# One fused addition a tile, seven PSUM banks handed out per operation, VectorE's small tiles in the eighth, and written-out engine lists

**Profile.** One profiled execution on the slowest core, in us unless ns is written; L12 is line 12 of the kernel. 1 busy time (PEld: TensorE's weight loads), 2 busy tenths in 40 slices (PEclk: granted clock), 3 DMA queues, 4 the chain that ended last, 5 costly groups with the idle time before them and its releaser, 6 DMA issues.

```text
span 247.7 us, 3799 instructions
## 1 busy us (share of the span) xinstructions
PE 210.5 (85%) x1252; PEld 173.6 (70%) x1252; DVE 208.8 (84%) x335; ACT 159.5 (64%) x258; POOL 178.1 (72%) x127
## 2 busy tenths in 40 slices
PE   0346998395999999999999999999999999479960
PEld 0235786153689896887898968878979678379950
DVE  3998499969869999599999998999999789945355
ACT  2695785386685645957898369678983750872540
POOL 1529567995765499966986899988869996853162
PEclk9999999979799999999999999999999999759995
DMA  7985000000000000000620200010002000200105
GB/s 230 266 258 169 1 0 3 0 1 0 0 3 0 1 3 1 0 3 0 165 91 0 85 0 0 0 67 18 3 0 85 0 3 0 85 0 33 56 0 169
DMA packets 10773, 11.12 MB, mean 45 GB/s; under 512 B 648, under 2 KB 10120, under 8 KB 10760
## 3 DMA queue, kind: packets, MB, share of 16 engines
q1 hardware_dynamic: 9488, 9.96, 12.7%
q10 hardware_dynamic: 1272, 0.99, 1.5%
HBM read 6.76 MB, written 4.19 MB: 44 GB/s over the span
## 4 chain that ended last, share of the span: by engine, by line
PE 43%; POOL 18%; issue 13%; DVE 12%; ACT 7%; DMA 3%; POOLq 1%; SPq 0%; DVEq 0%; ACTq 0%
PE slot L763 7%; PE slot L764 6%; PE slot L765 6%; POOL hy_rows L412 5%; POOL xc L404 4%; DVE xc L1004 4%; PE slot L759 4%; PE obank L857 4%; PE obank L864 4%; PE obank L856 4%; DMA rs<-L_attn_W_in 3%; POOL rs L463 2%; PE obank L763 2%; PE obank L764 2%; PE obank L765 2%
## 5 line engine op out<-in xcount | busy, mean ns | idle before, releaser
L763 PE MATMUL slot<-xn_hi,w_in_lo 128*128 128x512 f32 x128 | 53.6, 419 | 3.3 <-DVE xn_lo L993 2.0
L764 PE MATMUL slot<-xn_lo,w_in_hi 128*128 128x512 f32 x128 | 52.4, 409 | 0.0
L765 PE MATMUL slot<-xn_hi,w_in_hi 128*128 128x512 f32 x128 | 52.2, 408 | 0.0
L404 POOL TENSOR_TENSOR xc<-xc,tap 128x1021 f32<-128x1021 f32 x16 | 39.7, 2481 | 10.8 <-DVE xc L1004 10.5
L412 POOL TENSOR_TENSOR hy_rows<-hy_rows,sz 128x1024 f32<-128x1024 f32 x16 | 33.8, 2111 | 16.9 <-DVE hy_rows L1033 16.9
L1004 DVE SCALAR_TENSOR_TENSOR xc<-slot,cw,xc 128x1023 f32<-128x1023 f32 (+1 forms) x32 | 40.4, 1261 | 5.2 <-ACT tap L630 5.0
L1033 DVE TENSOR_TENSOR_SCAN hy_rows<-decay,xc 128x1024 f32<-128x1024 f32 x16 | 40.1, 2505 | 1.5 <-ACT xc L642 1.5
L763 PEld LDWEIGHTS slot<-xn_hi,w_in_lo 128*128 128x128 f32 x128 | 25.4, 198 | 11.6 <-DVE xn_lo L993 3.0
L857 PE MATMUL obank<-w_out_hi,y_hi 128*128 128x256 f32 x128 | 32.7, 287 | 0.0
L856 PE MATMUL obank<-w_out_lo,y_hi 128*128 128x256 f32 x128 | 32.6, 287 | 0.0
L765 PEld LDWEIGHTS slot<-xn_hi,w_in_hi 128*128 128x128 f32 x128 | 25.2, 197 | 6.2
(11 more groups left out here) (105 smaller groups left out, 496.3 us busy)
## 6 DMA issues: line engine op xcount, KB each, us to landing
y<-fx SPq DMA_DIRECT2D x7, 512.0 KB, 2.9
x_in<-L_attn_x SPq DMA_DIRECT2D x3, 1024.0 KB, 5.9
x_in<-L_attn_x SPq DMA_DIRECT2D x2, 512.0 KB, 4.3
rs<-L_attn_W_in SPq DMA_DIRECT2D x2, 512.0 KB, 9.5
fx<-L_attn_W_out SPq DMA_DIRECT2D x1, 512.0 KB, 12.4
y<-fx SPq DMA_DIRECT2D x2, 256.0 KB, 2.1
fx<-L_ffn_weight ACTq DMA_DIRECT2D x1, 256.0 KB, 5.3
xc<-L_attn_B_log ACTq DMA_DIRECT2D x1, 256.0 KB
```

The costliest lines, as they stand in the source:

```text
L404: pool.tensor_tensor(xc[:, c, TAPS - 1:], xc[:, c, TAPS - 1:], tap0[:, c % 2, 0:n], ALU.add).then_inc(conv_ready, 1)
L763: pe.matmul(dst, w_lo, m_hi, start=first, stop=False)
L764: pe.matmul(dst, w_hi, m_lo, start=False, stop=False)
L765: return pe.matmul(dst, w_hi, m_hi, start=False, stop=last)
```

**Starting point.**

| quantity | value |
|---|---|
| median of 3 runs | 248.0 us (247.46 to 248.4) |
| the profiled execution | 249.63 us, its span 247.7 us |
| TensorE matmul busy | 210.5 us (85%), 1252 instructions |
| VectorE busy | 208.8 us (84%), 335 instructions |
| ScalarE busy | 159.5 us (64%) |
| GpSimd busy | 178.1 us (72%) |
| second addition of a tile, L1071 | 32 times, mean 419 ns |
| GpSimd's low part of `W_out`, L486 | one, 128x1024, 2400 ns |
| last matmul ends | 239.1 us after the span's start |
| chain that ended last | PE 43%, POOL 18%, issue 13%, DVE 12%, ACT 7%, DMA 3% |

**Reference program.**

```python
xn = layernorm(x)                                  # no weight, no bias
# branch 1: a small state space block on xn
xi, z = split(xn @ W_in.T, 2)                      # 512 + 512 columns
xc = silu(causal_conv4(xi, conv_w) + conv_b)       # one filter per channel
s_C = (xc @ W_x.T)[..., 16:]
h[t] = 0.95 * h[t - 1] + xc[t]                     # scan over the 1024 tokens
y = h * (s_C @ exp(B_log).T) * silu(z)
r = xn + y @ W_out.T
attn = (r - mean(r)) * rsqrt(var(r) + 1e-5) * ln_g + ln_b
# branch 2: xn and weight are quantised to a 6-bit grid with one scale per 32 values, then multiplied
ffn = dequant(xn) @ dequant(weight).T + bias
out = x + attn + ffn
```

**Modification.**

- PSUM is one tile of seven banks (`work`), and each use in each batch is given its banks by a table (`X_AT`, `Z_AT`, `OUT_AT`, ...). The eighth bank (`cbank`) holds VectorE's decay constant, the moments `mv`, the block maxima `amax` and the inverse scales `sinv`, which were in SBUF.
- `x` and `xn` of a batch lie side by side in one SBUF tile (`rows`). `W_out` is centred once in the prologue (the mean over the output columns is taken off), so that the row's mean need not be summed, and one addition of 512 elements takes both halves of an output tile. The result goes to memory from `x`'s own rows; the fourth batch is loaded into the first one's place after the first one's stores.
- The second norm is then only a scaling; in the last batch VectorE does it together with the final addition.
- The step lists with their loop are replaced by one written-out list for each engine, with an order of its own. The low parts of `W_in` move from VectorE to GpSimd. An output tile is two operations on TensorE (`out_ffn`, `out_y`).

```diff
-YLO_POOL = (0, 1, 2,)
+YLO_DVE = frozenset({(0, 3), (1, 3), (2, 3), (3, 3), (3, 1)})
...
-        slot = [ps(f"slot{i}", [P, SEQ]) for i in range(3)]
-        obank = [ps(f"obank{i}", [P, 2 * DM]) for i in range(2)]
+        work = ps("work", [P, 7 * HALF])
+        cbank = ps("cbank", [P, 2 * DM])
+        nbn = NT * NBLK
+        decay = cbank[:, 0:1]
+        mv = cbank[:, nbn:nbn + 2 * NT].rearrange("p (t n) -> p t n", n=2)
+        amax = cbank[:, 2 * nbn:3 * nbn]
+        sinv = cbank[:, 3 * nbn:4 * nbn]
...
+        X_AT = [[5, 1, 3, 5], [5, 0, 5, 5], [5, 5, 0, 4], [5, 0, 3, 0]]
+        OUT_AT = [[4, 3, 2, 4, 2, 1, 4, 0], [6, 3, 0, 6, 4, 2, 6, 2], [2, 2, 4, 3, 2, 0, 6, 6], [4, 0, 5, 3, 6, 1, 3, 2]]
...
+                    if b == 0:
+                        sp.wait_ge(stored, 16 * (i + 1))
+                        sp.dma_start(x_of(XS)[:, tiles(i), :], x_tiles(XS, i * HT, HT)).then_inc(x3_loaded[i], 16)
...
             def take(b, t):
-                if t % HT == 0:
-
-                    wait(dve, stored[t // HT], 16 * (b + 1))
+
                 wait(dve, o_ready, NT * b + t + 1)
-
-                dve.scalar_tensor_tensor(rs[:, t, :], x_in[:, b % XS, t, :], rstd1[:, b % XS, t:t + 1],
-                                         obank[t % 2][:, 0:DM], ALU.mult, ALU.add,
-                                         accum_out=rsum[:, t:t + 1]).then_inc(r_done, 1)
-                dve.tensor_tensor(fx[:, t, :], obank[t % 2][:, DM:2 * DM], x_in[:, b % XS, t, :],
-                                  ALU.add).then_inc(obank_free, 1)
+                both = rows[:, b % XS, :, t, :]
+                dve.tensor_tensor(both, out_bank(b, t).rearrange("p (h d) -> p h d", h=2), both,
+                                  ALU.add).then_inc(taken, 1)
...
-            act.activation(nmu2[:, cols], rsum[:, cols], ACT.Copy, scale=-1.0 / DM).then_inc(nmu2_ready, 1)
...
+                for t in range(cols.start, cols.stop):
+                    ins = dve.scalar_tensor_tensor(x_of(b)[:, t, :], xn_of(b)[:, t, :], rstd2[:, t:t + 1],
+                                                   x_of(b)[:, t, :], ALU.mult, ALU.add)
+                ins.then_inc(out_ready, 1)
```

More of the change, by code:

```diff
@@ L208, in build @@
         nmr1_ready = sem("nmr1_ready")
-        rstd1_kept = sem("rstd1_kept")
         xn_ready = sem("xn_ready")
@@ new lines, in _ @@
+            dequantise(0, 0)
+            gate(0, 2)
+            centre_w_out()
+            y_low(0, 0)
+            gate(0, 3)
+            y_low(0, 1)
+            w_out_low()
+            y_low(0, 2)
+            conv_tap0(1, 0)
+            rstd_1(2, 0)
+            dequantise(0, 1)
+            conv_tap0(1, 1)
+            conv_tap0(1, 2)
+            rstd_1(2, 1)
+            gate(1, 0)
+            gate(1, 1)
+            gate(1, 2)
+            conv_tap0(1, 3)
+            dequantise(1, 0)
@@ new lines, in _ @@
+            rstd_2(0, 0)
+            scale_g(0, 0)
+            gate(1, 3)
+            y_low(1, 0)
+            conv_tap0(2, 0)
+            dequantise(1, 1)
+            y_low(1, 1)
+            y_low(1, 2)
+            conv_tap0(2, 1)
+            rstd_2(0, 1)
+            scale_g(0, 1)
+            conv_tap0(2, 2)
+            conv_tap0(2, 3)
+            rstd_1(3, 0)
+            gate(2, 0)
+            gate(2, 1)
+            dequantise(2, 0)
+            gate(2, 2)
+            rstd_1(3, 1)
@@ new lines, in _ @@
+            gate(2, 3)
+            scale_g(1, 0)
+            dequantise(2, 1)
+            y_low(2, 0)
+            y_low(2, 1)
+            y_low(2, 2)
+            rstd_2(1, 0)
+            scale_g(1, 1)
+            conv_tap0(3, 0)
+            conv_tap0(3, 1)
+            rstd_2(1, 1)
+            conv_tap0(3, 2)
+            gate(3, 0)
+            conv_tap0(3, 3)
+            dequantise(3, 0)
+            gate(3, 1)
+            scale_g(2, 0)
+            dequantise(3, 1)
+            y_low(3, 0)
@@ new lines, in _ @@
+            normalise(0, 0)
+            normalise(0, 1)
+            xn_high(0, 0)
+            w_in_high(0)
+            xn_high(0, 1)
+            b_exponential()
+            w_in_high(1)
+            tap_3(0, 0)
+            tap_0(0, 0)
+            mask_b()
+            tap_3(0, 1)
+            tap_0(0, 1)
+            w_x_high()
+            tap_3(0, 2)
+            tap_0(0, 2)
+            tap_3(0, 3)
+            silu_x(0, 0)
+            tap_0(0, 3)
+            silu_z(0, 0)
+            silu_x(0, 1)
@@ new lines, in _ @@
+            normalise(1, 0)
+            silu_x(0, 2)
+            silu_x(0, 3)
+            silu_z(0, 1)
+            s_high(0)
+            normalise(1, 1)
+            silu_z(0, 2)
+            y_high(0, 0)
+            silu_z(0, 3)
+            xn_high(1, 0)
+            xn_high(1, 1)
+            xd_high(0, 0)
+            w_out_high()
+            w_ffn_high()
+            y_high(0, 1)
+            tap_3(1, 0)
+            tap_0(1, 0)
+            y_high(0, 2)
+            tap_3(1, 1)
+            y_high(0, 3)
@@ new lines, in _ @@
+            tap_0(1, 1)
+            tap_3(1, 2)
+            tap_0(1, 2)
+            silu_x(1, 0)
+            normalise(2, 0)
+            silu_x(1, 1)
+            xd_high(0, 1)
+            square(0, 0)
+            silu_x(1, 2)
+            tap_3(1, 3)
+            square(0, 1)
+            silu_z(1, 0)
+            normalise(2, 1)
+            silu_z(1, 1)
+            tap_0(1, 3)
+            silu_z(1, 2)
+            square(0, 2)
+            xn_high(2, 0)
+            xn_high(2, 1)
+            silu_x(1, 3)
@@ new lines, in _ @@
+            square(0, 3)
+            silu_z(1, 3)
+            moments(0, 0)
+            s_high(1)
+            tap_3(2, 0)
+            square(0, 4)
+            tap_0(2, 0)
+            norm_2(0, 0)
+            y_high(1, 0)
+            tap_3(2, 1)
+            tap_0(2, 1)
+            xd_high(1, 0)
+            y_high(1, 1)
+            square(0, 5)
+            y_high(1, 2)
+            silu_x(2, 0)
+            tap_3(2, 2)
+            silu_z(2, 0)
+            tap_0(2, 2)
+            square(0, 6)
@@ new lines, in _ @@
+            square(0, 7)
+            y_high(1, 3)
+            moments(0, 1)
+            tap_3(2, 3)
+            tap_0(2, 3)
+            silu_x(2, 1)
+            square(1, 0)
+            xd_high(1, 1)
+            norm_2(0, 1)
+            silu_x(2, 2)
+            square(1, 1)
+            silu_x(2, 3)
+            square(1, 2)
+            normalise(3, 0)
+            silu_z(2, 1)
+            silu_z(2, 2)
+            square(1, 3)
+            s_high(2)
+            silu_z(2, 3)
+            square(1, 4)
@@ new lines, in _ @@
+            xn_high(3, 0)
+            normalise(3, 1)
+            square(1, 5)
+            xd_high(2, 0)
+            xn_high(3, 1)
+            y_high(2, 0)
+            y_high(2, 1)
+            xd_high(2, 1)
+            moments(1, 0)
+            square(1, 6)
+            y_high(2, 2)
+            y_high(2, 3)
+            square(1, 7)
+            tap_3(3, 0)
+            tap_0(3, 0)
+            moments(1, 1)
+            tap_3(3, 1)
+            tap_0(3, 1)
+            tap_3(3, 2)
+            tap_0(3, 2)
@@ new lines, in _ @@
+            silu_x(3, 0)
+            norm_2(1, 0)
+            tap_3(3, 3)
+            tap_0(3, 3)
+            silu_z(3, 0)
+            norm_2(1, 1)
+            silu_x(3, 1)
+            silu_x(3, 2)
+            silu_z(3, 1)
+            square(2, 0)
+            silu_x(3, 3)
+            square(2, 1)
+            s_high(3)
+            square(2, 2)
+            square(2, 3)
+            square(2, 4)
+            square(2, 5)
+            xd_high(3, 0)
+            y_high(3, 0)
+            square(2, 6)
@@ new lines, in _ @@
+            square(2, 7)
+            moments(2, 0)
+            silu_z(3, 2)
+            xd_high(3, 1)
+            y_high(3, 1)
+            silu_z(3, 3)
+            moments(2, 1)
+            y_high(3, 2)
+            y_high(3, 3)
+            norm_2(2, 0)
+            square(3, 0)
+            norm_2(2, 1)
+            square(3, 1)
+            square(3, 2)
+            square(3, 3)
+            moments(3, 0)
+            square(3, 4)
+            square(3, 5)
+            moments(3, 1)
+            square(3, 6)
@@ L825, in cb_product @@
                     wait(pe, s_lo_ready, b + 1)
-                    if first(b):
+                    if b == 0:
                         pe.wait_ge(b_ready, 1)
-                for part, s_part in enumerate((s_lo, s_hi)):
+                for i, s_part in enumerate((s_lo, s_hi)):
                     for g in range(2):
-                        rows = slice(HP * g, HP * (g + 1))
-                        mm = pe.matmul(slot[SLOT_CB[c]][:, half(g)], b_t[rows, c * P:(c + 1) * P], s_part[rows, :],
-                                       start=part == 0, stop=part == 1)
+                        part = slice(HP * g, HP * (g + 1))
```

(186 more changed lines are left out.)

958 lines of the change are left out of this document (478 added, 480 removed).

**Predicted.** TensorE was taken to bound the middle, leaving gains at the two ends: 248 - 3.5 (head) - 5 (VectorE relief) - 3 (drain) - 1.5 (end) = 235 us, range 228 to 243.

**After the run.** The edit saved 6.9% of the run time.

The changed kernel takes 231.5 us (median of 5, 229.9 to 234.75) against 248.0 us: the ratio is 0.9306, 95% interval 0.9252 to 0.9361, so it is 16.5 us faster. Ratios leave out executions more than 1.5% above the fastest one of the same kernel.

A forecast was written before the change was run, and what follows sets the result against it.

The forecast's parts named there:

- The small tiles in PSUM I take as neutral: VectorE's small tiles, moved to a PSUM bank: taken as neutral, with no term in the sum.
- The middle is bound by TensorE and nothing else can be won there: From 75 to 180 us TensorE is busy for 104.85 of 105.00 us; the change takes none of its work away.
- VectorE's single addition a tile gives 0.29 us a tile, and this relief fills 5 idle us: VectorE's output tiles: 9 us over 32 tiles saved, filling about 5 of 11 idle TensorE us at the two ends.
- The head gains 3.5 us, first product at about 17 us: Kernel start: the ScalarE copy goes first; GpSimd's low part of W_in ends last, at about 17 us; 3.5 us gained.
- The drain gains 3 us because quantised products run ahead of y: Last batch, 206 to 218 us: six of eight quantised products run before y is ready, filling the wait; about 3 us.
- The end, 1.5 us: After the last matmul (8.6 us before): one scaling, one multiplication and one GpSimd product go; 1.5 us.
- The rival, a fixed order in which one late operation stops its engine: Fourth batch's load waits for first's store, stalling VectorE's statistics; some 15 us TensorE idle gives 250 us; slower 0.06.

**Why the prediction was right in its number and wrong in its cause.**

The forecast was 235 us (228 to 243) and the time is 231.5 us. The main cause of the gain is one that the forecast had set aside: VectorE's small tiles, above all the scan's decay constant, were moved from SBUF to a PSUM bank, so that VectorE's operations no longer keep GpSimd's out, or wait for them. With these tiles put back into SBUF, and nothing else changed, the kernel took 246.5 us: 15.0 of the 16.5 us were gone. That the number came out near is luck: a part taken as worth nothing made up for terms that, without it, brought 2 us and not 13. What the tiles do is shown in the new order of work; in the old one they were not tried.

- **"The small tiles in PSUM I take as neutral": the step that failed.** It was put at 0 us without a reason, and access cost is indeed small: the shortest scan takes 2259 ns with its constant in SBUF and 2226 ns in PSUM. The cost lies in the holding: with the tiles in SBUF the new order's scan takes on average 3078 instead of 2273 ns, the quantisation 1757 instead of 1205, GpSimd's last tap 2531 instead of 2084 ns: 20 us more on VectorE and 23 us more on GpSimd, and TensorE starves in the middle (75 to 200 us), busy for 118.23 of 125 us instead of 123.82. The trace of before held the hint: the last tap had a mean of 2481 ns, although its median was 1998 ns; the longest took 3977 ns.
- **The middle is bound by TensorE and nothing else can be won there: right for the kernel before** (busy for 104.85 of 105.00 us), and it holds after (123.82 of 125 us). But it holds only while VectorE and GpSimd keep up; in the new order with SBUF tiles they do not.
- **VectorE's single addition a tile gives 0.29 us a tile, and this relief fills 5 idle us: mis-sized.** The listed durations overlap. A whole take lasted 0.83 us, not 0.97, and now lasts 0.68 us; with two instructions again VectorE's busy time rose by 2.1 us in all. Put on top of the small tiles in SBUF, the two instructions cost another 0.3%, under 1 us and within the noise; put into the changed kernel alone, its four times (230.8 to 237.0 us) decide nothing. The idle time of TensorE between first product and last matmul did fall by 5.4 us, where this relief and the drain were to fill 8. But with the single addition kept and the small tiles in SBUF it was 17.6 us, more than the 13.1 us before, so it is not the addition that brought it down.
- **The head gains 3.5 us, first product at about 17 us: right where the weight arrived in time** (16.8 to 16.9 us in three variants with this head), 19.66 us in the profiled execution, where the weight came late and one of its multiplications took 2.73 us, not 0.69, beside a GpSimd operation. What these 3 us are worth by themselves was not isolated.
- **The drain gains 3 us because quantised products run ahead of y: the mechanism is in the trace.** The 4.5 us of TensorE's idle time there are gone, and the granted clock stays full (0.74 before, from 206 to 222 us). Both nearly hold with the small tiles in SBUF too (TensorE busy for 35.48 of its last 36.80 us, clock 1.00), as does the earlier first product (16.91 us). Yet head, order, banks, drain and additions without the PSUM tiles left the kernel only 0.9% faster than before, where the forecast had put 13 us on them: the ends gained, and the held operations took it back between them.
- **The end, 1.5 us:** last matmul to end went from 8.6 to 8.0 us, 0.6 us. VectorE's last scalings seem held by GpSimd there too: four of them took 2.71 us while GpSimd multiplied, two pairs that mostly ran alone 0.86 and 0.88 us.
- **A term that was missing** is the granted clock. Three stretches with a mean of about 0.75 behind the head became none (each kernel also has a slow head), and TensorE's busy time between first product and last matmul fell by 7.9 us with no work taken from it. By an estimate some 6 us of that are the clock: TensorE was busy for 24.0 us in the three stretches, and three quarters of that would do at the full level. The forecast read a clock of 0.82 in its drain rows and gave it no term.
- **The rival, a fixed order in which one late operation stops its engine:** not met here. Outside its first wait, of 2.3 us, VectorE's statistics waited for x for 0.4 us in all. It is real elsewhere: with the same operations written out in the step order of the kernel before, ScalarE's last scalings waited 18.1 us for GpSimd, and the kernel took 262.7 us.

What stays open: how the old order would run with these tiles in PSUM (its bank tables leave no bank for them, and it was not tried), and so whether the new order matters beyond freeing the bank. The durations of before give a rough measure of what VectorE could save there, its waits apart: 232 ns on each of 16 scans, 180 ns on each of 8 quantisations and 150 ns on each of 8 negated means are 6.4 us, and 397 ns on each of 16 taps are as much again on GpSimd. That the new order puts more work of both engines side by side, and so needs the tiles in PSUM more, is seen in the scan's median with SBUF tiles: 2306 ns in the kernel before, 3256 ns in the new order.

**What to carry to other kernels.**

Where VectorE and GpSimd both run most of the time, look at the minimum, median and maximum of one operation's durations, not at its mean alone: a duration far above the minimum, with an end that follows the other engine's operation, points to a lockout. A tiny operand (a constant, a row of scales, moments) in a spare PSUM bank can free a whole 1024-element instruction of it; here, with the one column of constants back in SBUF, the kernel took 239.1 us, 7.6 us more. And a forecast whose number comes out right still wants its largest term undone on the chip.

**What the runs showed of the hardware that was not expected.**

- The lockout works both ways and lasts nearly to the end of the instruction ahead: GpSimd's tap of 2.0 us took 3.91 us behind a scan, a scan of 2.3 us took 3.49 us behind a gate, and VectorE's block scale of 0.18 us was stretched to 1.18 us behind a gate, with a single SBUF input.
- A scan with its constant in PSUM and its data in SBUF took at most 2290 ns in 16 cases; with the constant in SBUF it took up to 4086 ns.
- The two groups of small tiles taken out of PSUM together cost 6.1%, alone 3.0% (the scan's constant) and 1.3% (the others, from two executions): the costs of collisions seem to do more than add.
- Where VectorE waited 1.4 to 1.8 us for a weight's transfer, its prologue ran into GpSimd's and one multiplication took 2.7 to 2.8 us instead of 0.69; the first product came at 19.7 to 20.1 us instead of 16.8 to 16.9 us. The three profiled executions with the late weight took 234.75, 235.1 and 238.9 us, 4.3 to 4.9 us above the fastest of their kernels; that the weight is the reason was not tested.
- In the kernel before, the first twelve products of 512 columns followed each other at 0.43 us from 20.47 us on, while the record of the granted clock says 1.00 for 0 to 25 us. The spacing of the matmuls tells the speed better than the record does.
